# Halved token normalisation, direct waits, fewer identity products and a split fold unit at the turns of a four-layer attention kernel

**Profile.** How to read it: one execution, slowest core, us unless ns; L and a number is a source line. 1 busy time by engine, 2 the same in 40 slices (tenths; PEclk the granted TensorE clock), 3 DMA queues, 4 the chain that set the end, 5 groups by cost and what they waited for, 6 DMA issues and landing times.

```text
span 381.8 us, 7676 instructions; the slowest of 8 cores (362.6 to 381.8 us)
## 1 busy us (share of the span) xinstructions
PE 369.4 (97%) x2712; PEld 319.1 (84%) x2712; DVE 240.6 (63%) x558; ACT 201.8 (53%) x689; POOL 189.7 (50%) x128
## 2 busy tenths in 40 slices
PE   7999999999999999999999999999899999899996
PEld 6888887898899987888789789879778887787896
DVE  5888785375543347888648645325669996576553
ACT  5765653665343335656477444452546774484342
POOL 1259970897199299923087349960146461200200
PEclk9888888888888888889999999999999999999999
DMA  7659991268359259531146175582001000000000
GB/s 202 212 107 213 301 266 44 78 167 235 116 117 280 87 145 254 169 110 57 43 166 187 46 205 129 181 209 68 0 2 58 0 3 2 14 3 0 3 2 27
DMA packets 14664, 43.02 MB, mean 113 GB/s; under 512 B 2178, under 2 KB 4194, under 8 KB 14626
## 3 DMA queue, kind: packets, MB, share of 16 engines
q1 hardware_dynamic: 13328, 41.46, 38.9%
q10 hardware_dynamic: 1298, 1.07, 1.2%
HBM read 42.26 MB, written 0.26 MB: 111 GB/s over the span
## 4 chain that ended last, share of the span: by engine, by line
PE 87%; DVE 6%; issue 3%; ACT 2%; DMA 1%; POOL 1%; DVEq 0%; POOLq 0%
PE O_ps L349 9%; PE T L488 6%; PE A L296 5%; PE A L303 4%; PE A L297 4%; PE Q L303 4%; PE Q L296 4%; PE S L620 4%; PE Q L297 4%; PE S L473 4%; PE T L682 3%; PE M L327 2%; PE A L820 2%; PE M L473 2%; PE T L296 1%
## 5 line engine op out<-in xcount | busy, mean ns | idle before, releaser
L1448 POOL TENSOR_TENSOR W<-stage,W 128x1024 fp32r<-128x1024 f32 x51 | 121.1, 2375 | 19.6 <-ACT W L862 10.7
L1446 POOL CAST W<-stage 128x1024 fp32r<-128x1024 f32 x49 | 50.9, 1040 | 39.2 <-PE A L303 23.9
L1423 POOL TENSOR_TENSOR rstd<-mv,halves 128x2 f32<-128x2 f32 x10 | 7.6, 760 | 106.1 <-DVE mv L1152 106.1
L1049 ACT ACTIVATE S<-S,negmax 128x77 f32<-128x77 f32 x104 | 31.2, 304 | 13.6 <-DVE negmax L1302 11.4
L296 PE MATMUL Q<-hTh,W 128*128 128x256 f32 x124 | 36.1, 319 | 0.9 <-ACT hTh L883 0.5
L297 PE MATMUL Q<-hTh,W 128*128 128x256 f32 x124 | 32.9, 293 | 0.0
L943 ACT ACTIVATE S<-S,negmax 128x256 f32<-128x256 f32 x66 | 29.7, 453 | 5.9 <-DVE negmax L1225 5.8
L862 ACT ACTIVATE oTh<-O_ps 128x256 fp32r<-128x256 f32 (+1 forms) x36 | 15.9, 441 | 28.5 <-PE O_ps L349 27.2
L488 PE MATMUL T<-ident,prob 128*128 128x128 f32 x192 | 29.7, 298 | 0.4 <-DVE prob L1241 0.3
L349 PE MATMUL O_ps<-probT,V 128*64 128x256 f32 x192 | 29.5, 423 | 0.1
L862 ACT ACTIVATE probT<-T 128x512 f32<-128x512 f32 x24 | 14.3, 598 | 27.8 <-PE T L488 27.8
(11 more groups left out here) (275 smaller groups left out, 1050.8 us busy)
## 6 DMA issues: line engine op xcount, KB each, us to landing
stage<-w_in SPq DMA_DIRECT2D x53, 512.0 KB, 5.4
W<-w_in SPq DMA_DIRECT2D x20, 384.0 KB, 6.7
W<-w_in SPq DMA_DIRECT2D x8, 512.0 KB, 6.6
bias<-bias_in ACTq DMA_DIRECT2D x7, 128.0 KB, 3.2
stage<-w_in SPq DMA_DIRECT2D x2, 256.0 KB, 5.2
bias<-bias_in SPq DMA_DIRECT2D x2, 128.0 KB, 5.1
mln<-mln_in SPq DMA_DIRECT2D x2, 128.0 KB, 7.6
out<-X SPq DMA_DIRECT2D x2, 128.0 KB, 2.3
```

The lines of the kernel that those rows point to most:

```text
L1049: e = nc.scalar.activation(scores, scores, ACT.Exp, bias=negmax[:, u, i:i + 1], accum_out=sums[:, u, i:i + 1])
L1446: nc.gpsimd.tensor_copy(high(i), staged(i)).then_inc(pool_high, 1)
L1448: nc.gpsimd.tensor_tensor(low(i), staged(i), high(i).bitcast(F32), ALU.subtract).then_inc(pool_split, 1)
```

**Old kernel.**

| what | us |
|---|---|
| device time, median of 3 runs | 383.84 (383.34 to 386.34) |
| profiled execution, its own time | 383.62 |
| its span, slowest core | 381.8 |
| spans of the eight cores | 362.6 to 381.8 |
| TensorE busy | 369.4 (97%) |
| VectorE busy | 240.6 (63%) |
| ScalarE busy | 201.8 (53%) |
| GpSimd busy | 189.7 (50%) |

**Computes.**

```python
def reference(x, ctx_768, mask, ...):        # x (8,256,256), ctx (8,77,192)
    x = block(x, ctx_768, L0)                # phases 0, 1, 2
    x = block(x, ctx_768, L1)                # phases 3, 4, 5
    x = masked_attention(x, ctx_768, mask, L2)   # phase 6, normalised after
    return block(x, ctx_768, L3)             # phases 7, 8, 9

def block(x, ctx, w):
    h = layer_norm(x, ln1); x = attention(h, h) + x      # "self", 16 heads of 64
    h = layer_norm(x, ln2); x = attention(h, ctx) + x    # "cross", 77 keys
    p = layer_norm(x, ln3) @ w1 + b1                     # "ff"
    return (p[..., :1024] * gelu(p[..., 1024:])) @ w2 + b2 + x
```

**Change tried.** The two token tiles are normalised in two instructions each, one per half of the features, and each transpose waits for its half. GpSimd's power and VectorE's first low half wait directly. Phases 8 and 9 have 14 identity products before their transposes, where they had 17. After a cross phase, half of the last fold unit is issued before the transposes and the other half after them, and ScalarE copies the third unit out between its first and its second part of the gain and offset, where no masked phase follows.

```diff
-IDLE_PRODUCTS = {8: 17, 9: 17}
+IDLE_PRODUCTS = {8: 14, 9: 14}
...
         for k in range(KT):
             for j in range(JT):
-                if k == 0:
-                    if masked:
+                if masked:
+                    if k == 0:
                         pe.wait_ge(x_done, JT * (g - 1) + j + 1)
-                    else:
-                        pe.wait_ge((xhat_ready, xhat_by_act)[j], norms(g))
+                else:
+                    pe.wait_ge((xhat_ready, xhat_by_act)[j], KT * (norms(g) - 1) + k + 1)
...
         if g in FOLD_AFTER:
             for u in range(1, ahead):
                 fold_unit(pe, g, u)
+            if PHASES[g][0] == "cross":
+
+                fold_unit(pe, g, MPAIRS - 1, (0,))
         if g + 1 < len(PHASES):
             pe_turn_x(pe, g + 1)
         if g in FOLD_AFTER:
+            if PHASES[g][0] == "cross":
+                fold_unit(pe, g, MPAIRS - 1, (1,))
+                return
             for u in range(ahead, MPAIRS):
                 fold_unit(pe, g, u)
...
-        nc.scalar.activation(xhat[:, 1, :], xhat[:, 1, :], ACT.Copy, scale=rstd[:, 1:2]).then_inc(xhat_by_act, 1)
+        for k in range(KT):
+            half = xhat[:, 1, k * P:(k + 1) * P]
+            nc.scalar.activation(half, half, ACT.Copy, scale=rstd[:, 1:2]).then_inc(xhat_by_act, 1)
...
             act_xhat(act, g + 1)
-            act_hT_high(act, g + 1)
-        if folds:
+
+            early = folds and g + 1 != MASKED_PHASE
+            act_hT_high(act, g + 1, (lambda: fold_copy(2)) if early else (lambda: None))
+            if early:
+                fold_copy(3)
+        if folds and g + 1 == MASKED_PHASE:
             fold_copy(2)
             fold_copy(3)
...
-        nc.vector.tensor_scalar(xhat[:, 0, :], X[:, 0, :], mv[:, 0, 0:1], rstd[:, 0:1],
-                                ALU.subtract, ALU.mult).then_inc(xhat_ready, 1)
+        for k in range(KT):
+            half = slice(k * P, (k + 1) * P)
+            nc.vector.tensor_scalar(xhat[:, 0, half], X[:, 0, half], mv[:, 0, 0:1], rstd[:, 0:1],
+                                    ALU.subtract, ALU.mult).then_inc(xhat_ready, 1)
...
-        hold(dve, hT32_by_dve, n)
+        dve.wait_ge(hT32_by_dve, n)
         minus(hTl[:, 0, :], first, hTh[:, 0, :]).then_inc(hT_ready, 1)
...
-        hold(pool, ln_stats, JT * (g + 1))
+        pool.wait_ge(ln_stats, JT * (g + 1))
         nc.gpsimd.tensor_tensor(rstd[:, :], mv[:, :, 1], halves[:, :], ALU.pow).then_inc(rstd_ready, 1)
```

More of the change, by code:

```diff
@@ L1426, in pool_bias @@
         n = norms(g) - 1
-        hold(pool, xhat_ready, n + 1)
+        hold(pool, xhat_ready, KT * (n + 1))
         hold(pool, bias_loaded[n % 2], 16 * (n // 2 + 1))
@@ L1434, in pool_stream @@
         if PHASES[g][0] != "masked":
-            hold(pool, xhat_ready, norms(g))
+            hold(pool, xhat_ready, KT * norms(g))
         for n, i in enumerate(chunks):
```

**Effect.** Run time went down by 0.65%.

The kernel with the change took 381.22 us (median of five runs, 381.11 to 382.62) where the kernel before took 383.77 (five runs, 383.34 to 386.34): a ratio of 0.9935, 95% interval 0.9913 to 0.9956, or 2.55 us. The profiled execution took 381.26 us, its span was 379.4.

What follows compares the result with a forecast made beforehand. TensorE, busy 97% of the span, was taken as the bound, with gains at the turns between phases: 0.7 + 0.2 + 0.1 + 0.6 + 0.3 + 0.2 = 2.1 us off 383.84, so 381.8 us, 8 in 10 between 379.2 and 384.0.

Steps and rivals of the forecast that it cites:

- The identity products of phases 8 and 9: Before the transposes of phases 8 and 9: three products fewer give about 0.35 us each phase and stop being the limit.
- The direct waits: At the turns: 0.1 us back from GpSimd's earlier power; 0.1 us each for the direct wait ahead of the low halves.
- The halves: Normalising: VectorE's first half about 0.13 us earlier, ScalarE's second half later than its whole tile; second transposes gain little.
- The turn into phase 5: At 225.1 us: half a fold unit fills TensorE's idle 0.40 us, earlier copy may release the bank sooner; 0.6 us.
- The turn into phase 2: At 104.6 us: TensorE shows no idle, moving half a fold unit ahead only reorders work; 0 to 0.1 us.
- The turn into phase 7: At 273.1 us: TensorE idled 1.07 us; two shorter waits of GpSimd and the halves give 0.3 us.
- The 0.2 at the start: At the start of the kernel: a gain of 0.2 us, given without further reason.
- The way to a slower kernel: Half fold unit delays turns without TensorE idle, low halves come late, ScalarE's added instructions cost half a microsecond: 385.5 us.

**Why the prediction was right, and which of its steps were not.**

The forecast was 381.8 us, by a sum of 2.1 us gained, with a range of 379.2 to 384.0; measured were 381.22 us and 2.55. The range took in 383.84, no gain at all, so that the time alone tests little. The place was right: the turns. A stretch is here the time from the first product of one phase to that of the next; four stretches, from phase 4 to 5, 5 to 7, 7 to 8 and 8 to 9, gave 0.87 + 0.23 + 0.65 + 0.62 = 2.37 us. The main cause of the gain is that two pieces of work that did not belong to the serial chain ended last at the turns, and were moved or cut: ScalarE's copy of a fold unit at the turn into phase 5 (0.81 us are lost again when it is put back) and the identity products of phases 8 and 9 (1.03 of 1.27 us are lost again with 17 in place of 14). The chain behind them then became shorter by direct waits. The total came out near the forecast by some luck: two terms were too small, one had its cause wrong, and one did not show.

**The identity products of phases 8 and 9: right in kind, too small.** The forecast gave three products fewer 0.35 us a phase and the direct wait of VectorE 0.1, 0.9 in all; the two phases gave 0.65 + 0.62 = 1.27 us. The 0.35 is a miscount: it is three of the 34 trace records that take 3.96 us, but 17 products make these 34 records, so three products are six records, 0.70 us. With 14 products the time from the first of them to the transposes fell from 3.80 to 3.18 us. The reading that they ended 0.2 us behind VectorE's tile was off too: the transposes began at 359.64, 0.45 us behind it, and 0.30 us behind ScalarE's tile (358.83 + 0.51), the later of the two:

```profile
358.83 0.51 ACT L876 ACTIVATE xhat<-xhat,rstd 128x256 f32<-128x256 f32 x1 [2.51 <-POOL rstd L1423]
```

With 17 products put back into the changed kernel 1.03 of that was lost again, and the transposes started behind the last product at 340.17 us with their input complete at 339.90. Fewer products and the early copy alone, put into the kernel before, gave 0.30 and 0.32 us, just that distance, since then the chain is the limit; with the direct waits besides it was 0.57 and 0.58. So the two edits need each other: the shorter chain without the cut products gave 0.11 to 0.13 us.

**The direct waits: mis-sized.** The forecast expected 0.1 us from GpSimd's earlier start, but gave it no term of its own in the sum for phases 8 and 9. GpSimd started 0.10 earlier (0.09 us after the aggregation, not 0.19), and its power also took 0.70 us in place of 0.77. Added to fewer products and the early copy, the two direct waits gave 0.27 and 0.26 us in the stretches from 7 to 8 and 8 to 9, where 0.1 for VectorE's part was counted, and 0.14 through the masked phase. GpSimd's 0.17 leaves 0.10 for VectorE's wait; neither wait was tried without the other.

**The halves: right for the turns.** The forecast said that VectorE's first half would be there 0.13 us earlier, and that ScalarE's two fixed costs would eat most of that. VectorE's first half takes 0.34 us against 0.41 for the whole tile, so 0.07 earlier; ScalarE takes 0.69 us for its two halves and 0.51 for the whole tile. With whole tiles put back the turns were 0.03 to 0.07 us longer, but the stretch from 4 to 5 was 0.36 shorter, by a start of VectorE in the middle of phase 4 that is no longer late (below): with that counted the halves cost more than they gave, 164.68 us against 164.45 in the four stretches.

**The turn into phase 5: the size of the right order by luck, the step behind it wrong.** The forecast of 0.6 us rested on TensorE's idle 0.40 us ahead of the transposes, which half a fold unit would fill; the earlier copy was left 0.2. The turn gave 0.87, and the half unit gave none of it: with the unit put back behind the transposes the stretch was 32.92 us, with it split 32.96. With the copy alone put back it was 33.77, against 33.83 before: the copy carries 0.81 of the gain, and without it all the rest of the change, the filled idle time included, is worth 0.06. The idle time ahead of the transposes was not the end of the turn; the first product waited, behind all of its inputs, for a bank that ScalarE had still to copy out. The kernel before showed it: the copy stood two lines ahead of that product in the chain that ended last, and the product's own row has a wait of 0.33 us for it (227.55, `[0.33 <-ACT foldT L1064]`).

**The turn into phase 2: right for the core that counts.** 0 to 0.1 us was forecast for the stretch from 1 to 2, where TensorE had no idle time; it was 0.17 on a core with the lower clock and 0.85 at full clock. The core at full clock does not set the time.

**The turn into phase 7 and the start.** 0.3 us was forecast for the former and 0.23 came, 0.14 of it by the direct waits. The 0.2 at the start stood on no row, and nothing can be seen of it: the first product of phase 0 came at 7.7 to 9.9 us on the cores of before and at 7.4 to 9.9 with the change, and on the cores with the lower clock the first product of phase 4 at 193.57 to 193.78 and at 193.33 to 193.78.

**The way to a slower kernel** that the forecast named, the half unit delaying a turn where TensorE was busy, is real but another part of the change covers it. On a core with the lower clock the transposes into phase 2 began 0.73 us later after the first product of phase 1 (35.62 us, not 34.89), and the stretch still became 0.17 shorter. With the whole change but the copy left late, it took 37.93 us there, 0.67 more than before, and TensorE idled 0.74 us ahead of the first product of phase 2; so it was the copy that came too late, not the low halves that the forecast named.

**What was not needed.** The kernel before with three of the parts, 14 identity products, the early copy and the direct waits, took 164.52 us in the four stretches, the whole change 164.68. Halved tiles and a split fold unit are worth 0.20 us there if the late start of VectorE (0.36 us, with them) is left aside, and cost 0.16 with it.

**What to carry to other kernels.**

An idle gap on the busiest engine is not a gain until the wait behind it is looked at: filling the idle time ahead of the transposes gave at most 0.06 us as long as the next product waited for a bank, and the copy that frees the bank gave 0.81 us. Where filler work and a serial chain end within some tenths of a microsecond of each other, shorten both together, and measure each alone as well as both. Count a gain on the core that ends last: here the turn into phase 2 gave 0.85 us on cores at full clock and 0.17 on those that set the time.

**What the hardware showed besides.**

**A third clock.** The granted clock fell to 0.81 at 12 to 13 us and came back at 171 to 176, while TensorE stayed busy. The windows of core 4 with the change:

```profile
12.00:175.00 163.00, 161.72 (x1152) 139.66 (x1152) 105.76 (x240) 88.23 (x297) 110.66 (x68) 0.81 0.60 166
175.00:379.00 204.00, 196.09 (x1500) 169.41 (x1498) 129.02 (x304) 108.03 (x388) 76.97 (x50) 1.00 0.23 66
```

0.81 of the full clock is neither of the two levels, 2.4 and 1.2 GHz. It hit pairs of cores (0, 1, 6 and 7 in the profile of before, 2 to 5 in that of the change). It came back at 174.5 to 175.5 us before, at 174.4 to 176.0 with the change, and at 171.0 to 172.9 with whole tiles; what ends it is not shown. The Trainium skill, page "TensorE: Matmul & The Clock Gate", section "Seeing it yourself", tells of a limiter at 13/16 that takes a whole die and holds while the load lasts; the ratio agrees (0.81), while in these traces only pairs of cores had it and it was released under full load.

**A late start of VectorE.** In the middle of phase 4 VectorE waits for ScalarE's high half. With the change (core 0):

```profile
195.56 0.60 ACT L868 ACTIVATE oTh<-O_ps 128x512 fp32r<-128x512 f32 x1 [0.48 <-issue]
...
196.61 0.69 DVE L1149 TENSOR_TENSOR oTl<-O_ps,oTh 128x512 fp32r<-128x512 f32 x1 [0.75 <-ACT oTh L868]
```

With the change but whole tiles:

```profile
195.93 0.60 ACT L869 ACTIVATE oTh<-O_ps 128x512 fp32r<-128x512 f32 x1 [0.48 <-issue]
...
196.62 0.69 DVE L1148 TENSOR_TENSOR oTl<-O_ps,oTh 128x512 fp32r<-128x512 f32 x1 [0.39 <-ACT oTh L869]
```

It starts 0.45 us after its input in the one and 0.09 in the other. TensorE's wait of 0.30 us that follows is there before, with the change, with the fold unit put back behind the transposes, and with fewer products and the early copy alone. It is missing in the two kernels that have whole tiles and direct waits at once: the change with whole tiles, and the kernel before with fewer products, early copy and direct waits. So it doesn't follow any one part of the change. What holds VectorE there was not tried.
